# Moving the value mix behind the channel mix at the hand-over of two RWKV slots

**Profile.** How to read it: one execution, slowest core, us unless ns; L and a number is a source line. 1 busy time by engine, 2 the same in 40 slices (tenths; PEclk the granted TensorE clock), 3 DMA queues, 4 the chain that set the end, 5 groups by cost and what they waited for, 6 DMA issues and landing times.

```text
span 1820.0 us, 26243 instructions
## 1 busy us (share of the span) xinstructions
PE 1535.4 (84%) x8996; PEld 726.4 (40%) x8996; DVE 1218.2 (67%) x1929; ACT 1139.3 (63%) x2020; POOL 161.8 (9%) x116
## 2 busy tenths in 40 slices
PE   3989988798799995589989879789998679787978
PEld 1333333255455541233333326445454235433543
DVE  6899996586655425699999468665542649534853
ACT  4777776366576766377777626567777547534654
POOL 0000000273000000000000037200000003000300
PEclk8999999999899997799999989989999789988999
DMA  4000000000000002000000000000000100100000
GB/s 163 1 20 1 19 1 0 0 2 2 1 1 1 1 1 108 33 1 19 12 7 1 1 1 2 1 1 1 1 1 1 47 23 3 48 24 0 2 1 24
DMA packets 7906, 26.19 MB, mean 14 GB/s; under 512 B 864, under 2 KB 1120, under 8 KB 7136
## 3 DMA queue, kind: packets, MB, share of 16 engines
q1 hardware_dynamic: 7776, 24.48, 3.8%
HBM read 19.23 MB, written 4.19 MB: 13 GB/s over the span
## 4 chain that ended last, share of the span: by engine, by line
PE 48%; DVE 21%; issue 18%; ACT 9%; POOL 4%; DMA 0%; DVEq 0%; ACTq 0%; POOLq 0%; SPq 0%
PE banks_upper L1157 7%; PE banks_upper L302 4%; DVE b_m L588 4%; PE banks_upper L1004 3%; PE banks_lower L297 2%; DVE b_mx L633 2%; PE banks_lower L439 2%; PE banks_upper L810 2%; PE banks_upper L1006 2%; PE banks_lower L1578 2%; PE banks_lower L1175 2%; PE banks_lower L1586 2%; PE banks_lower L797 1%; PE banks_lower L1004 1%; ACT b_rs L320 1%
## 5 line engine op out<-in xcount | busy, mean ns | idle before, releaser
L439 PE MATMUL banks_lower<-b_m,layer_weights 128*128 128x512 f32 x512 | 254.1, 628 | 64.2 <-DVE b_m L588 40.3
L1239 ACT ACTIVATE b_vs<-banks_upper 128x512 f32<-128x512 f32 x256 | 139.5, 600 | 112.0 <-PE banks_upper L1006 111.6
L439 PEld LDWEIGHTS banks_lower<-b_m,layer_weights 128*128 128x128 f32 x512 | 92.7, 194 | 208.4 <-DVE b_m L588 78.2
L302 PE MATMUL banks_upper<-b_sq,wts 128*128 128x512 f32 x272 | 143.0, 654 | 26.8 <-ACT b_sq L312 23.2
L1157 PE MATMUL banks_upper<-b_vs,b_m 128*64 128x512 f32 x512 | 139.2, 618 | 4.6 <-issue 4.2
L317 ACT ACTIVATE b_rs<-banks_upper,wts 128x512 f32<-128x512 f32 x128 | 86.2, 691 | 40.8 <-PE banks_upper L302 40.4
L588 DVE SCALAR_TENSOR_TENSOR b_m<-b_sq,layer_weights,b_hp 128x512 f32<-128x512 f32 x160 | 110.1, 748 | 0.0
L297 PE MATMUL banks_lower<-x,wts 128*128 128x512 f32 x112 | 68.8, 748 | 42.2 <-DVE x L1503 29.2
L307 ACT ACTIVATE b_sq<-banks_lower 128x512 f32<-128x512 f32 x88 | 51.6, 594 | 76.6 <-PE banks_lower L297 62.9
L906 POOL TENSOR_TENSOR b_m<-b_m,b_sq 128x512 f32<-128x512 f32 x8 | 9.9, 1273 | 987.6 <-DVE b_sq L941 987.6
L302 PEld LDWEIGHTS banks_upper<-b_sq,wts 128*128 128x128 f32 x272 | 50.7, 206 | 115.8 <-ACT b_sq L307 56.3
(11 more groups left out here) (317 smaller groups left out, 3521.8 us busy)
## 6 DMA issues: line engine op xcount, KB each, us to landing
layer_weights<-layer_w SPq DMA_DIRECT2D x8, 836.5 KB, 5.4
context<-ctxT SPq DMA_DIRECT2D x4, 1024.0 KB, 6.8
wts<-w SPq DMA_DIRECT2D x1, 2308.0 KB, 14.5
x_in<-xT SPq DMA_DIRECT2D x8, 256.0 KB, 6.3
outT<-x SPq DMA_DIRECT2D x8, 256.0 KB, 2.3
kept<-x_in SPq DMA_DIRECT2D x4, 256.0 KB, 2.1
residual<-x SPq DMA_DIRECT2D x4, 256.0 KB, 2.1
b_kp<-x SPq DMA_DIRECT2D x4, 256.0 KB, 2.6
```

Of the source, the lines that this page charges most:

```text
L302: nc.tensor.matmul(B(g), W("mean"), flat("sq", g), start=True, stop=True).then_inc(var_done, 1)
L439: return nc.tensor.matmul(out, lwt[l % 2][:, LW[name]:LW[name] + P], rhs, start=start, stop=stop)
L1239: nc.scalar.activation(h_(n), banks[4 + n % 3][:, :], ACT.Gelu).then_inc(gelu_done, 1)
```

**Starting point.**

- time, median of three: 1821.7 us (1818.49 to 1821.95)
- the profiled execution: time, span: 1821.95 us, 1820.0 us
- busy in the span: PE, DVE, ACT, POOL: 84%, 67%, 63%, 9%
- 24 to 330 us (RWKV stack, first half; 306 us): PE, DVE, ACT busy: 264.0, 264.1, 218.0 us
- granted clock there: 0.96
- chain that ended last, 60 to 138 us: issue, the mixes (L588), the first scan (L633): 26.3%, 15.7%, 8.6%

**Task.**

```python
for l in range(n_layer):
    h = layer_norm(x, ln1_w[l])
    prev = time_shift(h)
    k = jnp.einsum('btc,oc->bto', h * tm_mix_k[l] + prev * (1 - tm_mix_k[l]), tm_k_w[l])
    v = jnp.einsum('btc,oc->bto', h * tm_mix_v[l] + prev * (1 - tm_mix_v[l]), tm_v_w[l])
    r = jax.nn.sigmoid(jnp.einsum('btc,oc->bto', h * tm_mix_r[l] + prev * (1 - tm_mix_r[l]), tm_r_w[l]))
    wkv = wkv_scan(k, v, time_decay[l], time_first[l])
    x = x + jnp.einsum('btc,oc->bto', r * wkv, tm_o_w[l])
    h = layer_norm(x, ln2_w[l])
    prev = time_shift(h)
    kk = jnp.einsum('btc,fc->btf', h * cm_mix_k[l] + prev * (1 - cm_mix_k[l]), cm_k_w[l])
    vv = jnp.einsum('btf,of->bto', jnp.square(jax.nn.relu(kk)), cm_v_w[l])
    rr = jax.nn.sigmoid(jnp.einsum('btc,oc->bto', h * cm_mix_r[l] + prev * (1 - cm_mix_r[l]), cm_r_w[l]))
    x = x + rr * vv
```

**Change tried.** The two value mixes of the coming time chunks no longer stand at the end of the slot's list but behind the channel mix of the next slot. TensorE makes the channel chunks' first FFN product, `up(0)`, ahead of the value products. The centering of `to` is made ahead of `up(0)` and into bank B(0) instead of A(0), and ScalarE copies it back ahead of the first relu; the value products, which write the same bank, wait for that copy.

```diff
--- before.py
+++ after.py
@@ -472,19 +472,18 @@
             for g in times:
                 pe.wait_ge(k_mixed, per_layer(i, tl, g))
                 mm(A(g), tl, "tk", flat("m0", g)).then_inc(keys, 1)
+            if times == (0, 1):
+                mm(B(0)[:, 0:P], tl, "to", W("center")).then_inc(w_product, 1)
+            up(0)
+            if times == (0, 1):
+                pe.wait_ge(w_centered, weights_at(i, tl))
             for g in times:
                 pe.wait_ge(v_mixed, per_layer(i, tl, g))
                 mm(B(g), tl, "tv", flat("m1", g)).then_inc(values, 1)
-            up(0)
-            if times == (0, 1):
-                pe.wait_ge(k_copied, per_layer(i, tl, 0))
-                mm(A(0)[:, 0:P], tl, "to", W("center")).then_inc(w_product, 1)
             up(1)
             down(0)
             up(2)
             down(1)
-            if times == (0, 1):
-                pe.wait_ge(w_centered, weights_at(i, tl))
             for g in times:
                 pe.wait_ge(r_mixed, per_layer(i, tl, g))
                 pe.wait_ge(k_copied, per_layer(i, tl, g))
@@ -544,11 +543,11 @@
                 nc.scalar.activation(c_bias[:, 0:1], B(0)[:, 2 * P:2 * P + 1], ACT.Copy).then_inc(w_centered, 1)
                 act.wait_ge(w_product, weights_at(i, LAYERS + 1))
                 nc.scalar.activation(W("f_w2"), B(1), ACT.Copy).then_inc(w_centered, 1)
-            relu(0)
             if times == (0, 1):
                 act.wait_ge(w_product, weights_at(i, tl))
-                nc.scalar.activation(lwt[tl % 2][:, LW["to"]:LW["to"] + P], A(0)[:, 0:P],
+                nc.scalar.activation(lwt[tl % 2][:, LW["to"]:LW["to"] + P], B(0)[:, 0:P],
                                      ACT.Copy).then_inc(w_centered, 1)
+            relu(0)
             square(0)
             relu(1)
             for g in times:
@@ -622,10 +621,10 @@
                 norm_vector(dve, i, f"tm{tl}", par(tl, "ln1"), times)
                 diff(dve, i, f"tm{tl}", times)
                 mix_time(dve, i, tl, times, "mix_k", "m0", k_mixed)
-                mix_time(dve, i, tl, times, "mix_v", "m1", v_mixed)
             norm_vector(dve, i, f"cm{cl}", par(cl, "ln2"), channels)
             diff(dve, i, f"cm{cl}", channels)
             mix_channel("cmix_k", "m0", ck_mixed)
+            mix_time(dve, i, tl, times, "mix_v", "m1", v_mixed)
             if times:
                 dve.wait_ge(wdec_done, i * LAYERS + (tl + 1))
             for g in times:
@@ -694,7 +693,6 @@
             norm_vector(dve, i, f"tm{tn}", par(tn, "ln1"), coming)
             diff(dve, i, f"tm{tn}", coming)
             mix_time(dve, i, tn, coming, "mix_k", "m0", k_mixed)
-            mix_time(dve, i, tn, coming, "mix_v", "m1", v_mixed)
 
         def ev_seqs(g):
             return seqs("vs", g)
```

**Forecast.** The prediction took VectorE to set the pace at the slot hand-overs, with 14 waits of 0.48 us making 6.7 us. Added to 1821.7 us, it gave 1828.3 us, within 1824.3 to 1830.8 us.

**Effect.** Run time went up by 0.64%.

The changed kernel took 1837.12 us (median of four runs, 1830.13 to 1842.4), against 1821.83 us before: a ratio of 1.0064 with a 95% interval of 1.0039 to 1.009, so slower, by 11.7 us as the ratio has it and by 15.3 us between the medians. It was forecast at 1828.3 us, within 1824.3 to 1830.8 us. The runs of the changed kernel also lie further apart than those of before (12.3 us against 4.2 us), and three of these four are among the dearer ones: all 37 executions of the changed kernel together have a median of 1831.0 us and a mean of 1832.8 us. The profiled execution took 1829.25 us with a span of 1827.4 us, and so shows one of the milder cases.

What follows compares the result with a forecast made beforehand.

Steps and rivals of the forecast that it cites:

- The direction: Whole kernel: slower, chance 0.73, against 0.21 for within 0.2% and 0.06 for faster.
- VectorE's wait: At the channel norm of each hand-over, VectorE waits 0.45 to 0.5 us for ScalarE's second exponential pair; 6.7 us over 14.
- run without a gap into the scan: At the slot hand-over, VectorE works without a gap from the previous slot's end through the scan and sets the pace.
- The failed step: Value products on TensorE: values arrive later, but their use is some 7 us off; no term in the sum.
- The slack that the prediction counted on: ScalarE ahead of the logarithm: idles 2.12 us until VectorE's denominator sum, so the FFN chain does not set the pace.
- the earlier start of 0.85 us: FFN's first matmul and relu come some 0.85 us earlier in each hand-over, which buys nothing.
- The strongest way to the other side: If the FFN chain paced VectorE's 1.21 us sigmoid wait, 14 x 0.85 = 12 us gained, 1810 us; chance of faster 0.06.

**Why the prediction was wrong: one term was right, the other was missing.**

**The direction and VectorE's wait were right.** The step said that the two value mixes which stood ahead of the channel norm on VectorE had covered ScalarE's second exponential pair, that VectorE would now wait some 0.45 to 0.5 us ahead of the channel norm in each of 14 hand-overs (where one slot of the recurrent stack passes into the next), and that this comes to 6.7 us (added to 1821.7 us this is 1828.4 us, not the 1828.3 us that it gave). It also took VectorE to run without a gap into the scan; in every second hand-over it waits 0.42 us at the norm of the time chunks, before the change too, which does not touch this step. The trace shows mostly 0.39 us of idle time ahead of the channel norm, and slots without a fall of TensorE's clock (clean slots) of 35.02 us instead of 34.55, 0.47 us more. With TensorE's idle time filled by two unused products, which leaves only this wait, the kernel took 1827.7 us; with one of the two value mixes put back ahead of the norm as well, 1821.0 us. The difference is 6.7 us (7.8 us between the means).

**The failed step is the one on TensorE.** The prediction said of the value products only that they "arrive later, but their use is some 7 us off", and gave their move no term in the sum. Their use was indeed not late. What they had done before was to keep TensorE busy for 1.9 us while the channel mix was not ready. Taken out of there, they left it idle for 2.1 to 2.85 us ahead of the first FFN product instead of 1.47 us, in every hand-over. Behind the shorter gap the granted clock was 1.00 in all 14 hand-overs; behind the longer one it fell to as low as 0.50 (1.2 GHz) in 6 of 14, and a pair of products, one for either chunk, took up to 3.4 us in place of 1.98 us. The 2.85 us is itself in part an effect: it appears only right behind a slot with a fall.

**The slack that the prediction counted on held at full clock only.** It read ScalarE's 2.12 us of idle time ahead of the logarithm as room on the FFN chain, and took the earlier start of 0.85 us as useless. In the slots of the changed kernel without a fall that reading stands: ScalarE idles 2.2 us there, and VectorE waits 1.21 us for the sigmoid as before, although the chain now carries the value products, 1.7 us, behind its start. In the slots with a fall TensorE ran from the first FFN product to the last without idling, ScalarE's room was down to 0.50 to 0.76 us, and VectorE waited 1.41 to 1.71 us for TensorE's last FFN product. So 1.4 to 1.7 us lost on slow products reached the end of the slot as 0.45 to 0.76 us; in one slot of another execution 3.1 us lost reached it as 2.1 us.

**The main cause of the loss.** It has two parts, told apart by a set of four kernels on one chip: the changed kernel 1836.2 us; with TensorE's gap filled 1827.7 us; with half of the value mix put back 1829.6 us; with both 1821.0 us, beside 1822.1 us for the kernel before. VectorE's wait costs 6.7 us and the fall of TensorE's clock behind the longer idle gap the rest, 8.5 us by these medians. The 8.5 us lean on five runs that lie far apart: the means of the same runs give 5.9 us, the ratios 5.3 us, and in the two profiled executions the slots hold 6.7 us more in the changed kernel (5.6 us in the twelve from 1 to 6, 1.1 us in the last two of the second half), so 5 to 7 us is the better size of the missing term. The forecast of 1828.3 us, the sum without the clock term, is what the kernel with the filled gap took. That it was missed by 8.8 us is in part the draw of the four runs with the median of 1837.12 us; over all 37 executions the median, 1831.0 us, is 2.7 us above the forecast and the mean, 1832.8 us, 4.5 us above.

**The spread.** Over these 37 executions the time runs from 1827.6 us at a granted clock of 0.939 to 1842.4 us at 0.931, against 1817.9 to 1825.4 us in 24 runs of the kernel before and 1826.2 to 1831.3 us in eight with the gap filled. It goes with the clock, but not only with the hand-overs: of the 7.0 us between the two profiled executions of the changed kernel 2.9 us lie in the slots and 3.9 us behind the stack, in work that the change does not touch.

**The strongest way to the other side did not come.** It was that an earlier FFN start would shorten each slot by 0.85 us. In the kernel with the gap filled and half of the value mix put back, which has neither wait nor fall, the first FFN product started 0.66 us earlier in the slot than before (33.36 us behind the last slot's first scan instead of 34.02 us), and the slot still took 34.55 us: VectorE's denominator sum, the logarithm, the table load and the sigmoid set it.

**Order of the two halves of the change.** With TensorE's order changed alone and VectorE's kept, the kernel took 1842.1 us in four runs on another chip, 20.9 us above the kernel before there (ratio 1.013), where the whole change lost 14.1 us (ratio 1.0061). VectorE's reordering thus takes back some of what TensorE's loses, 7 us by these medians and 12 us by the ratios: it costs its own wait, but lets the first FFN product start earlier, so that the idle gap is mostly 2.1 to 2.4 us and not 3 us, and a fall mostly costs 0.45 to 0.76 us and not 1.4 to 1.7 us.

**What stays open.** Which hand-overs fall is not settled by the length of the gap. With TensorE's order alone 2.97 us was followed by full clock in one hand-over and by a fall in another, and in the two profiled executions of the changed kernel the clock fell behind all five gaps of 2.11 or 2.12 us and behind none of the four of 2.30 us. In the profiled pair (changed kernel against filled gap) the slots hold 6.7 us of falls where the spans differ by 8.3 us. Another 2.2 us lie behind the stack, a stretch of 762.8 to 769.7 us in the profiled kernels that does not follow any edit; whether it has to do with the change was not tried.

**What to carry to other kernels.**

When work is moved on one engine, ask what it covered: here the value mixes covered a wait for ScalarE, and the value products shortened a gap on TensorE behind which its clock can fall. Work on an engine that is off the critical path can still be worth its place if it sits in a gap ahead of a dense chain, and two products that nobody reads in that gap gained 5 to 8.5 us, according to how the runs are averaged. If a kernel's runs begin to spread after a reordering, compare the granted clock by slot, and count how much of the spread lies in the slots at all, before looking for a new wait.

**What the runs showed of the hardware.**

The clock fell behind short idle gaps, and not always. Count of the 14 hand-overs of each profiled execution, by the idle time ahead of the first FFN product:

| kernel | idle ahead, us | first product slow |
|---|---|---|
| gap filled | 0.4 to 0.64 | 0 of 14 |
| gap filled, half mix put back | 0.58 to 0.81 | 0 of 14 |
| before | 1.47 | 0 of 14 |
| changed | 2.12 to 2.85 | 6 of 14 |
| changed, second execution | 2.11 to 2.85 | 7 of 14 |
| half mix put back | 2.30 to 2.86 | 4 of 14 |
| TensorE's order alone | 2.97 to 3.19 | 7 of 14 |

The price of one fall depends on the slack behind it: 0.45 to 0.76 us, once 2.1 us, in the changed kernel; 1.2 to 1.4 us with half of the mix put back, where the slot is 0.47 us shorter; 1.4 to 1.7 us with TensorE's order alone, where the chain starts latest.
